# GAT node phase of a graph network: shift added in an earlier phase, gathers that pass over blank rows, two norms on one root and reciprocal

## What was changed

In the GAT edge products SyncE now also loads x2, VectorE adds the shift (`gat_b`) to it, and SyncE stores the sum in `xb`, two node tiles per edge tile, three edge tiles late; the loads of the small parameters move ahead of that copy. The node phase loads `xb` in place of x2; TensorE takes the shift off again for the first norm with one more matmul of 33 rows (minus the shift, in a high and a low part). GpSimd clears each gather tile and gathers with a bound, so that rows that point at the zero rows move nothing. The roots of both norms (of tiles two apart) are taken into one small tile, and one reciprocal covers all three columns. Rings are deeper: 8 gather tiles and 8 PSUM tiles (4 before), 4 output tiles (2 before).

```diff
@@ edge_products
+            if shifted and not attention:       # in VectorE's step, after the scores of a tile
+                late = t.back(3)
...
+                        for j in range(2):
+                            node = Tile(late.i, 2 * late.b + j, 2 * late.u)
+                            dve.wait_ge(nodes_in[node.slot(4)], 16 * node.turn(4) + 16)
+                            nc.vector.tensor_tensor(nodes[:, node.slot(4), :], nodes[:, node.slot(4), :], shift[:], ALU.add).then_inc(shift_done, 1)
@@ node_gat, GpSimd
-                    gather(nc, t, order.place, s.edge_out, g[:, r, :], gathered[r])
...
-                    nc.gpsimd.tensor_tensor(xb[:, t.slot(4), :], x[:, t.slot(8), :], shift[:], ALU.add).then_inc(xb_done, 1)
+                nc.gpsimd.memset(g[:, m % 8, :], 0.0).then_inc(cleared, 1)
...
+                nc.gpsimd.indirect_dma_start(out=g[:, r, :], out_offset=None, in_=s.edge_out,
+                                             in_offset=bass.IndirectOffsetOnAxis(ap=order.place[:, m:m + 1], axis=0),
+                                             bounds_check=SLOTS - 1, oob_is_err=False).then_inc(gathered[r], 16)
@@ node_gat, TensorE
-                add_tiles(pe, s, ps_y[r][:], (x[:, t.slot(8), :], g[:, r, :])).then_inc(y_done, 1)
+                pe.matmul(ps_y[r][:], ones_k[:], back_k[:], start=True, stop=False, skip_group_check=True)
+                pe.matmul(ps_y[r][:], s.ident, x[:, r, :], start=False, stop=False, skip_group_check=True)
+                pe.wait_ge(gathered[r], 16 * t.turn(8) + 16)
+                pe.matmul(ps_y[r][:], s.ident, g[:, r, :], start=False, stop=True, skip_group_check=True).then_inc(y_done, 1)
@@ node_gat, VectorE
-                    n1.invert(dve, t1)
...
-                if t3.exists(NT):
-                    n2.invert(dve, t3)
+                if t1.exists(NT + 2):
+                    dve.wait_ge(rooted, 2 * t1.m + 2)
+                    nc.vector.reciprocal(rs[:, t1.slot(4), :], dev[:, t1.slot(4), :]).then_inc(inverted, 1)
@@ node_gat, ScalarE
-                    n1.root(act, t)
-                if t2.exists(NT):
-                    n2.root(act, t2)
+                    nc.scalar.activation(dev[:, t.slot(4), 0:2], mv[:, t.slot(4), :, 1], ACT.Sqrt, bias=s.eps).then_inc(rooted, 1)
+                    nc.scalar.activation(dev[:, t.slot(4), 2:3], mv[:, t.slot(4), 1, 1:2], ACT.Sqrt, bias=s.eps_squared, scale=1.0 + EPS).then_inc(rooted, 1)
@@ gnn_program
-                          dots=("w_gat", "a_src_row", "a_dst_col"), gain=gain)
+                          dots=("w_gat", "a_src_row", "a_dst_col"), gain=gain, shifted=(s.inputs["gat_b"], s.xb))
-        node_gat(nc, s, by_dst, "res2", s.x2, s.x3, out, (s.inputs["gat_g"], s.inputs["gat_b"]))
+        node_gat(nc, s, by_dst, "res2", s.xb, s.x3, out, (s.inputs["gat_g"], s.inputs["gat_b"]))
```

More of the change, by code:

```diff
@@ L1268, in _ @@
             W.load(sp)
+            if not attention:
+                sp.dma_start(w_nat[:].rearrange("p (k n) -> p k n", n=D),
+                             s.inputs[dots[0]].rearrange("(k p) n -> p k n", p=P)).then_inc(d_loaded, 16)
+                sp.dma_start(arow[:], s.inputs[dots[1]].partition_broadcast(P)).then_inc(d_loaded, 16)
+                sp.dma_start(acol[:], s.inputs[dots[2]]).then_inc(d_loaded, 16)
+                sp.dma_start(emb[:], s.inputs["et_emb"].partition_broadcast(P)).then_inc(emb_loaded, 16)
             if shifted:
@@ L1285, in _ @@
                     sp.wait_ge(nodes_out[b], 16 * (NT // 4))
[L1286 to L1291, removed]
         @f.block.gpsimd
@@ L1328, in step @@
                 gather(nc, t, order.key_idx, table, xk[:, r, :], g_key[r])
-                if shifted and t.m >= LATE:
+                if shifted and attention and t.m >= LATE:
                     shift_nodes(t.m - LATE)
@@ L1333, in _ @@
             unrolled(ET, 0, step)
-            if shifted:
+            if shifted and attention:
                 for pair in range(ET - LATE, ET):
@@ L1375, in step @@
                         nc.vector.tensor_tensor(out, ps_s[:, 0:H], part_s[:, b, :], ALU.add).then_inc(s_read, 1)
-            tiles(dve, ET, 1, step)
+                if shifted and not attention:
+                    late = t.back(3)
+                    if late.exists(ET):
+                        for j in range(2):
+                            node = Tile(late.i, 2 * late.b + j, 2 * late.u)
+                            dve.wait_ge(nodes_in[node.slot(4)], 16 * node.turn(4) + 16)
+                            nc.vector.tensor_tensor(nodes[:, node.slot(4), :], nodes[:, node.slot(4), :], shift[:], ALU.add).then_inc(shift_done, 1)
+            if shifted and not attention:
+                dve.wait_ge(shift_loaded, 16)
+            tiles(dve, ET, 4 if shifted and not attention else 1, step)
         @f.block.scalar
@@ L1982, in node_gat @@
     with phase(nc, name) as f:
[L1983 to L1989, removed]
-        loaded = [f.sem(f"loaded{b}") for b in range(8)]
@@ L1991, in node_gat @@
[L1991 to L1995, removed]
+        U, K1 = 8, 33
+        x, g = f.sb("x", [P, 8, D]), f.sb("g", [P, 8, D])
+        ps_y = [f.psum(f"y{b}", [P, D]) for b in range(8)]
@@ new lines, in node_gat @@
+        centred, y2 = f.sb("centred", [P, 2, D]), f.sb("y2", [P, 4, D])
+        z3, z4 = f.sb("z3", [P, 4, D]), f.sb("z4", [P, 4, D])
+        gain, spread = f.sb("gain", [P, D]), f.sb("spread", [K1, D])
+        ones_k, high, back_k = f.sb("ones_k", [K1, P], F32R), f.sb("high", [K1, D], F32R), f.sb("back_k", [K1, D], F32R)
+        st1, st2, mv = f.sb("st1", [P, 4, 6]), f.sb("st2", [P, 4, 6]), f.sb("mv", [P, 4, 2, 2])
+        dev, rs, shifts = f.sb("dev", [P, 4, 3]), f.sb("rs", [P, 4, 3]), f.sb("shifts", [P, 4, 2])
@@ new lines, in node_gat @@
+        loaded = [f.sem(f"loaded{b}") for b in range(8)]
+        gathered = [f.sem(f"gathered{b}") for b in range(8)]
+        stored3, stored4 = [f.sem(f"stored3{b}") for b in range(4)], [f.sem(f"stored4{b}") for b in range(4)]
+        params, parts_ready, blanked, cleared = (f.sem(n) for n in ("params", "parts_ready", "blanked", "cleared"))
+        y_done, chunked1, chunked2, averaged1, averaged2 = (f.sem(n) for n in ("y_done", "chunked1", "chunked2", "averaged1", "averaged2"))
+        centred_done, rooted, inverted, shifted, y2_done, z3_done, z4_done = (f.sem(n) for n in (
+            "centred_done", "rooted", "inverted", "shifted", "y2_done", "z3_done", "z4_done"))
@@ L1997, in _ @@
+        SL = 12
         @f.block.sync
         def _(sp):
-            for ap, src in zip((gain, shift), affine):
-                sp.dma_start(ap[:], src.partition_broadcast(P)).then_inc(params, 16)
+            sp.dma_start(gain[:], affine[0].partition_broadcast(P)).then_inc(params, 16)
+            sp.dma_start(spread[:], affine[1].partition_broadcast(K1)).then_inc(params, 16)
             def step(t):
@@ L2005, in step @@
                     if t.reuses(8):
-                        sp.wait_ge(y_done, t.m - 7)
-                        sp.wait_ge(xb_done, t.m - 7)
+                        sp.wait_ge(y2_done, t.m - 7)
                     sp.dma_start(x[:, r, :], rows(x_in, t.m)).then_inc(loaded[r], 16)
-                t = t.back(SL)
+                t = t.back(SL - 4)
                 if t.exists(NT):
-                    b = t.slot(2)
+                    b = t.slot(4)
                     sp.wait_ge(z3_done, t.m + 1)
@@ L2015, in step @@
                     sp.dma_start(rows(out, t.m), z4[:, b, :]).then_inc(stored4[b], 16)
[L2016 to L2019, removed]
+            tiles(sp, NT, SL - 4, step, U, 1)
+            for b in range(4):
+                sp.wait_ge(stored3[b], 16 * (NT // 4))
+                sp.wait_ge(stored4[b], 16 * (NT // 4))
         @f.block.gpsimd
         def _(pool):
-            pool.wait_ge(params, 32)
@@ L2038, in _, with clear @@
-            unrolled(NT, 2, step, U)
+            def clear(m):
+                if m >= 8:
+                    pool.wait_ge(y_done, m - 7)
+                nc.gpsimd.memset(g[:, m % 8, :], 0.0).then_inc(cleared, 1)
+            clear(0)
+            for m in range(NT):
+                r = m % 8
+                if m + 1 < NT:
+                    clear(m + 1)
+                pool.wait_ge(cleared, m + 1)
+                if m >= 8:
+                    pool.wait_ge(gathered[r], 16 * (m // 8))
+                nc.gpsimd.indirect_dma_start(out=g[:, r, :], out_offset=None, in_=s.edge_out,
+                                             in_offset=bass.IndirectOffsetOnAxis(ap=order.place[:, m:m + 1], axis=0),
+                                             bounds_check=SLOTS - 1, oob_is_err=False).then_inc(gathered[r], 16)
@@ L2040, in _ @@
         @f.block.tensor
         def _(pe):
+            pe.wait_ge(parts_ready, 5)
             def step(t):
[L2043 to L2047, removed]
-                add_tiles(pe, s, ps_y[r][:], (x[:, t.slot(8), :], g[:, r, :])).then_inc(y_done, 1)
```

(77 more changed lines are left out.)

## What the kernel has to compute

```python
# L2_gnn_ref
out = jnp.zeros((n, h_, d_), x.dtype).at[dst].add(msg).reshape(n, h_ * d_)
out = out + x
mu = jnp.mean(out, axis=-1, keepdims=True)
var = jnp.var(out, axis=-1, keepdims=True)
return (out - mu) / jnp.sqrt(var + LN_EPS) * ln_gamma + ln_beta
...
x = _layernorm(x + _L2_gnn_ref(x, ...), axis=-1)
x = _layernorm(x + _L3_gnn_ref(x, ...), axis=-1)
```

## Where the time went without the edit

| what | value |
|---|---|
| median of 3 runs | 2757.35 us (2755.85 to 2763.14) |
| the profiled execution's own time | 2762.96 us |
| its span | 2761.2 us |
| first load of res_x issued | 1947.4 us |
| first matmul of res_x | 1958.0 us |
| last load of res_x issued | 2178.8 us |
| transfers under way, 40 slices of the span | 41 to 365 GB/s |

### Profiler output for the unedited kernel

How to read it: one execution, slowest core, us unless ns; L and a number is a source line. 1 busy time by engine, 2 the same in 40 slices (tenths; PEclk the granted TensorE clock), 3 DMA queues, 4 the chain that set the end, 5 groups by cost and what they waited for, 6 DMA issues and landing times. The chain is left out here.

```text
span 2761.2 us, 41638 instructions
## 1 busy us (share of the span) xinstructions
PE 2262.3 (82%) x10820; PEld 1688.1 (61%) x10820; DVE 1712.2 (62%) x4489; ACT 1110.5 (40%) x2277; POOL 1221.9 (44%) x1032
## 2 busy tenths in 40 slices
PE   4309978999799996996999859978676499999775
PEld 3306756887688884774777658844222178888432
DVE  7837857999322223553799835567799833222577
ACT  0002326988322221332799823310377632222123
POOL 1754514676454452002788635400689622221146
PEclk7659988999899997998999979989899899999877
DMA  1133426886655554114699643313799831221135
GB/s 48 41 91 119 125 80 215 246 246 197 202 176 170 178 171 143 50 61 154 183 267 265 191 141 104 107 54 113 249 358 365 310 107 53 61 58 56 71 102 174
DMA packets 213515, 421.14 MB, mean 153 GB/s; under 512 B 47775, under 2 KB 49537, under 8 KB 212661
## 3 DMA queue, kind: packets, MB, share of 16 engines
q1 hardware_dynamic: 157748, 275.46, 29.6%
q0 software_dynamic: 55680, 144.72, 18.6%
HBM read 284.52 MB, written 148.49 MB: 157 GB/s over the span
## 5 line engine op out<-in xcount | busy, mean ns | idle before, releaser
L584 POOL DMA_INDIRECT qkv_xo<-x_d,other_idx x80 | 75.8, 947 | 444.7 <-PE qkv_ps_tk L573 416.6
L1364 DVE TENSOR_TENSOR qkv_prod<-qkv_ps_k,qkv_q 128x512 f32<-128x512 f32 x80 | 55.3, 691 | 313.2 <-PE qkv_ps_k L566 313.2
L1855 POOL DMA_INDIRECT ffn_x<-edge_out_d,place x80 | 125.1, 1564 | 245.3 <-DMA ffn_x<-x_d 231.8
L1404 ACT ACTIVATE values<-qkv_ps_v 128x512 f32 (+1 forms) x80 | 47.8, 597 | 392.9 <-PE qkv_ps_v L566 392.9
L584 POOL DMA_INDIRECT res_g<-edge_out_d,place x80 | 105.3, 1317 | 169.3 <-DMA res_shift<-in_gat_b 153.9
L1353 DVE TENSOR_TENSOR qkv_x_o_lo<-qkv_ps_to,qkv_x_o_hi 128x512 fp32r<-128x512 f32 x80 | 55.3, 691 | 179.5 <-ACT qkv_x_o_hi L1392 179.3
L1592 PE MATMUL res_ps_y<-res_x,packed 128*128 128x512 f32 x160 | 92.3, 660 | 81.8 <-DMA res_x<-x_d 41.2
L398 POOL DMA_INDIRECT table_d<-pay,slot x80 | 114.0, 1425 | 66.2 <-issue 66.2
L1649 POOL TENSOR_TENSOR sage_y<-sage_x,sage_half 128x512 f32<-128x512 f32 x80 | 103.7, 1297 | 86.9 <-ACT sage_z L638 66.8
L883 ACT ACTIVATE agg_hi<-agg_ps_t 128x512 fp32r<-128x512 f32 x80 | 47.9, 598 | 227.6 <-PE agg_ps_t L573 227.6
L566 PE MATMUL agg_ps_o<-agg_w_hi,agg_hi 128*128 128x512 f32 x320 | 133.3, 416 | 0.6 <-DVE agg_lo L842 0.6
(11 more groups left out here) (339 smaller groups left out, 7271.3 us busy)
## 6 DMA issues: line engine op xcount, KB each, us to landing
edge_out_d<-agg_o SPq DMA_DIRECT2D x80, 256.0 KB, 2.0
sage_x<-in_x SPq DMA_DIRECT2D x80, 256.0 KB, 3.3
x_d<-sage_z SPq DMA_DIRECT2D x80, 256.0 KB
qkv_nodes<-x_d SPq DMA_DIRECT2D x80, 256.0 KB, 3.2
xb_d<-qkv_nodes SPq DMA_DIRECT2D x80, 256.0 KB, 2.7
ffn_x<-x_d SPq DMA_DIRECT2D x80, 256.0 KB, 4.7
ffn_xb<-xb_d SPq DMA_DIRECT2D x80, 256.0 KB, 3.7
x_d<-ffn_z SPq DMA_DIRECT2D x80, 256.0 KB, 4.3
```

The costliest lines, as they stand in the source:

```text
L584: nc.gpsimd.indirect_dma_start(out=out, out_offset=None, in_=table, in_offset=bass.IndirectOffsetOnAxis(ap=idx[:, t.m:t.m + 1], axis=0)).t ...
L1364: nc.vector.tensor_tensor(prod[:, b, :], ps_k[:], q[:, b, :], ALU.mult).then_inc(k_read, 1)
L1404: nc.scalar.activation(values[:, bass.ts(t.m, D)], ps_v[:], ACT.Copy).then_inc(v_read, 1)
L1855: nc.gpsimd.indirect_dma_start(out=x[:, r, :], out_offset=None, in_=s.edge_out, in_offset=bass.IndirectOffsetOnAxis(ap=order.place[:, t.m: ...
```

## A guess before measuring

TensorE was taken to bound the GAT edge products, VectorE the node phase. Node phase 10 to 11 us less, against some 2 us in the tiles and about 10 us of late adds: about +1 us, 2758 us, range 2743 to 2775.

## On the chip

Change in run time: +0.82%.

The changed kernel took 2781.57 us (median of 4 runs, 2778.18 to 2785.38) against 2759.47 us before, now with a fourth run: a ratio of 1.0082, 95% interval 1.0068 to 1.0096. It is 22 us slower. Its profiled execution has a span of 2779.3 us against 2761.2.

A forecast was written before the change was run, and what follows sets the result against it.

The forecast's parts named there:

- The node phase would win 10 to 11 us: Node phase: less VectorE work per tile and an earlier start were to save 10 to 11 us in sum.
- one small operation fewer on VectorE: Node phase: dropping a separate reciprocal saves 0.07 us a tile; with fewer waits 0.09, so 6 to 7 us over 80 tiles.
- two fewer waits: Node phase, VectorE: they may bring the saving per tile from 0.07 to 0.09 us.
- an earlier first matmul: Node phase start: gathers no longer wait for the parameters; an estimated 4 us off the 10.6 us and the ramp.
- VectorE has room for 80 adds: GAT edge products: adds of about 0.65 us raise VectorE from 28 to about 41 of 50 us; TensorE should stay ahead.
- The copy's traffic would stretch the edge tiles by only some 2 us: GAT edge products: 210 GB/s on top of 107 may stretch the tiles by some 2 us in all.
- The forecast share of 0.9: GAT edge products: the DMA engines' share was expected near 0.9 with the copy, from 0.38 of 50 us before.
- The late adds would cost about 10 us at the end: End of GAT edge products: about two pairs still to store, load, add and store after the last product, about 10 us.
- The strongest way to a slower end: GAT edge products: full DMA, 5 us loads, VectorE's waits delay TensorE's low parts; 2778 us; slower overall had chance 0.28.

## Looking back

### Why the prediction was wrong

The forecast was no change, 2758 us; measured were 2781.57 us, 22 us slower than before. The main cause: the copy of x2 to xb in the GAT edge products runs through four buffers of one node tile each (slots), too few for loads and stores that land in 4.6 and 4.4 us, so VectorE, which makes the adds in its own program order, waits for node rows. That costs 15.9 us while the edge tiles run. The adds that are made three edge tiles late cost another 19.8 us after the last of them, and eight slots win back 8.7 of these. With eight slots, the same bytes and the same adds, the kernel took 2760.78 us in place of 2781.57.

- **The node phase would win 10 to 11 us: right.** The traces of the two kernels show 10.6 us (256.7 to 246.1), and with the node phase's part of the change alone the kernel took 2747.37 us against 2757.10, 9.7 us less (7 to 14 by the interval). The terms were close: one small operation fewer on VectorE, the engine that sets the pace there (5.9 us between its first and its last tile, where 6 to 7 were said; for the part of it put on two fewer waits no run has a number), and an earlier first matmul (4.6 us, where 4 were said for it and the ramp). The single trace flatters a little: five traces of the new node phase spread from 246.0 to 250.6 us, for a reason that stays open.
- **VectorE has room for 80 adds: right.** With the adds made on an idle tile, so that they waited for nothing, and the copy going on beside them, the 40 edge tiles took 191.3 us from the first to the last of TensorE's transposes, as without any adds. VectorE was then busy 40.46 of 50 us, where 41 were said, and eight adds in a row took 5.26 us, 0.66 each, where 0.65 was said.
- **The copy's traffic would stretch the edge tiles by only some 2 us: wrong, and this is the step that failed.** They were stretched by 15.9 us, from 4.92 to 5.32 us a tile. The sum set the load on the DMA engines against their capacity and found room. The forecast share of 0.9 came (0.89), and there was room: with eight slots the engines moved 327 GB/s at a share of 0.96 with TensorE at 50.00 of 50 us. But it never asked whether four slots could keep that many transfers under way. A slot is held for a load, an add and a store. At the times of the first edge phase, 3.2, 0.7 and 2.7 us, that is 6.6 us, and the four slots hold two pairs (two node tiles for each edge tile), so this is well inside two edge tiles of 4.92 us. At the landing times between 1650 and 1800 us, 4.9, 0.7 and 4.7, it is 10.3 us and no longer fits into 9.84. In these 150 us SyncE held 53 of its 54 loads back until a store had freed a slot, 86.1 us in all; with eight slots the trace shows no such wait. VectorE then waits up to 2.6 us at a time for node rows, and the low parts of the next edge tile, which stand behind the adds in its program, reach TensorE late.
- **The late adds would cost about 10 us at the end: the mechanism was right, the size was half.** From the last transpose to the softmax the kernel took 30.6 us in place of 10.8, 19.8 us more. The term that was mis-sized is the number of pairs. The forecast counted the two that the ring holds, about 5 us each. But four pairs, eight adds, stand behind the last scores in VectorE's program, and they too came at the ring's pace, one add in about 2.3 us: 19.8 us is 4.95 a pair. With the adds one edge tile late in place of three only two pairs stand there, and the tail was 9.6 us longer than before, 10.2 less than with four. Waiting for nothing, the eight adds took 5.26 us.
- **The strongest way to a slower end was named nearly as it came:** VectorE waiting in order for node rows, half a microsecond on 40 tiles, 2778 us. It was 0.4 us a tile, with loads that landed in 4.6 to 4.9 us. But it had been given as a case of full DMA engines, and it needed only slower landings and four slots. That its total lies so near the measured one is luck: it put 20 us on the tiles, where 15.9 fell, and the tail cost 9.8 us more than was said.

The sum by measured terms: +15.9 in the tiles, +19.8 in the tail, -0.5 at the phase's start, -10.6 in the node phase, +24.6 us. The phases that nobody touched differ by -6.5 us between the two traces, which gives the 18.1 of the spans; the timed runs say 22.1. Of the distance from the forecast of +1 us, 13.9 us lie in the tiles and 9.8 in the tail.

The Trainium skill, page "SBUF — State Buffer", section "The DMA setup-cost knee", puts a transfer at about 2 us plus its bytes over 436 GB/s; for 256 KB that is an estimate of 2.6 us. The copy's stores in the first edge phase agree (2.7 and 2.6 us in the two traces), its loads lie above (3.2 and 2.9), and the stores in the GAT edge products, at 4.4 us, do not agree. The page "DMA: Bandwidth & Descriptors" of the Trainium skill, section "Latency and other measured facts", gives an access to HBM as 0.2 us on average and 2 us at high load. The traces agree in direction: between 1650 and 1800 us the gathers of the edge tiles landed in 4.9 and 5.9 us in place of 3.4 and 3.6, as a stretch of it went from 107 to 285 GB/s; they do not show which part of the path it was.

Even with eight slots nothing is won: the edge products then take 236.4 us, 11 more than before, and the node phase gives back as much. All 11 lie after the last transpose.

### What to carry to other kernels

When work moves into another phase, size its ring of buffers by the landing times that the phase will have with the new traffic in it, not by those of a quiet phase: slots times the pace of the consumer must exceed store, load and compute together. Work that an in-order engine does for a side stream can hold up the main stream behind it, though the engine has idle time; the rows to look for are a wait of that engine on the side stream's DMA, and a wait of the issuing engine for a slot of the ring. And work made late is paid for at the phase's barrier: here about 5 us for each edge tile of lateness, with four slots. Count what stands behind the last main step in the program, not what the ring holds.

### What the runs showed of the hardware

The gathers that pass over rows moved fewer bytes but not fewer packets. The queue of the indirect transfers moved 144.72 MB in 55680 packets before and 131.84 MB in 55680 packets after; its share of the engines' time over the span fell from 18.6% to 17.2%. In a stretch of 50 us in the node phase the DMA share went from 1.01 at 368 GB/s only to 0.95 at 315 GB/s.

GpSimd cleared a 128x512 tile in 0.526 us, where its add on a tile of that size took 1.280 us.
